# Edge halves a round later, wide logarithms for two more chunks, adding stores last, and five edge halves on GpSimd

## The chip, the cores and the metric

The kernel runs on the 8 cores of one Trainium2 chip. Each core takes two of the sixteen images and never talks to the others. The metric is the device time in microseconds of the slowest core. The profile is of one execution, taken on its slowest core (core 3).

## The reference

```python
_gn(v): group normalisation over (H, W, C/32), 32 groups
# layer 0
x = x + conv_ref(_gn(x), weights)     # 1x1 products, a vertical shift per channel, gates from the mean
# layer 1: window sums along W (5) and along the channels (20)
s   = box_sum(v, 2, 5)                # v = _gn(x)
num = box_sum(s * s, 3, 20)
d   = box_sum(box_sum(v * v, 2, 5), 3, 20)
x = x + nan_to_num(num / (d * norm))  # norm: how many pixels a window has
```

x is (16, 56, 56, 384) in float32.

## The kernel before

Channels lie on the partitions (3 tiles of 128), pixels in the free dimension. An image is cut into 7 chunks of 8 rows (448 pixels). For each image layer 0 is one folded product: `project:c.n` is 16 matmuls for chunk c and channel tile n, and `keep:c.n` (ScalarE) writes the sum as x1 with its statistics. Layer 1 on a chunk goes so:

- `window:c` (VectorE, three scans, L1207) sums x1 over 5 pixels, `fix:c` (L1217) mends the windows cut by the border;
- `square:c` (ScalarE, L902) squares the normalised x1, `energy:c` (VectorE, three scans, L1230, and L1238) sums these squares; `ssq:c` (ScalarE, L914) squares the window sums;
- `low:c` (VectorE, L1249, first image only) takes the low halves of the squared sums in bf16;
- `edges:c` copies the 38 channel rows that neighbouring tiles need into an `edge` buffer (four DMAs, L643; for the second image two from SyncE and two from GpSimd), and `edge:c` (VectorE, L1259) takes their low halves;
- TensorE sums over 20 channels: `tile:c.n` does denominator and numerator of one channel tile with two alternating PSUM banks for the denominator; `dens:c` and `nums:c` do three tiles at once with three banks (`ps_dens`), which share a bank with the projections. L1322, L1323 and L1327 are products with the tile's own channels, L1332 those with the edge rows;
- the reciprocal is exp(-log): in `tile` on ScalarE by tile (L928, L931), in `logs:c` for three tiles at once (L948, L951), and by tile again for the very last chunk (L941, L944); `quotient:c.n` (L1266) or `ratio:c` (L1278) multiplies on VectorE;
- GpSimd issues a DMA that adds the ratio to the x1 already stored in HBM (L753, L762). The last chunk is added on VectorE (L1282) and stored by SyncE.

All engines walk one list of words, each taking the words that concern it, in order: an engine's queue is the list. `ROUND_BOTH` holds the second image's projections with the first image's windows, one round a chunk c: tiles of c, windows of c+2, projection of c+2. `ROUND_LAST` is what is left of the first image and then the second image's windows; `word@1` or `@2` says for which image a word is where it isn't the round's own. `done` counts chunks over both images, 0 to 13. Buffers for sums and edges alternate; the ratio has three buffers (`ratios`), each free when its adding DMA has landed (`s_acc`).

Of the kernel before, what the change touches and what calls it, by code (L numbers as in the profile page):

```python
# [155 lines left out]
def build(nc, g, at, xP, whT, whsT, wcT, w_p, w_r1, w_r2, vecs, blob, ones, outP):  # L156
# [26 lines left out]
    END = CHUNKS - 1  # L183
    EDGES, EDGE_N = edge_rows(C)
# [7 lines left out]
    with ctx:  # L192
# [313 lines left out]
        s_ep = [sem(f"edges_copied_by_pool{b}") for b in range(2)]  # L506
        s_el = sem("edges_low_written")
# [8 lines left out]
        s_last = sem("last_out_stored")  # L516

        def wait(eng, s, value):
# [39 lines left out]
        BY_CHUNK = ("low", "square", "window", "fix", "ssq", "energy", "edges", "edge", "tile", "quotient", "dens", "nums", "logs", "ratio")  # L558
# [72 lines left out]
        def copy_edges(eng, i, c, rows, copied):  # L631
# [7 lines left out]
            wait(eng, s_el, done - 1)  # L639
# [7 lines left out]
        def _(sp):  # L647
# [28 lines left out]
            def do(it, i):  # L676
# [20 lines left out]
                elif what == "ratio" and c == CHUNKS - 1:  # L697
# [21 lines left out]
        def _(pool):  # L719
# [10 lines left out]
            def do(it, i):  # L730
# [17 lines left out]
                elif what == "quotient" and n == KT - 1:  # L748
# [4 lines left out]
                    pool.dma_start(out_v[i - 1, c], ratio(done), accum_op=ALU.add).then_inc(s_acc[done % len(ratios)], 16)  # L753
                elif what == "edges" and i == B:

                    copy_edges(pool, i, c, EDGES[1::2], s_ep)
                elif what == "ratio" and c < CHUNKS - 1:

                    done = CHUNKS * (i - 1) + c
                    pool.wait_ge(s_st[c], 16 * i)  # L760
                    pool.wait_ge(s_rat, GM + KT * (c + 1))
                    pool.dma_start(out_v[i - 1, c], ratio(done), accum_op=ALU.add).then_inc(s_acc[done % len(ratios)], 16)  # L762
                elif what == "read" and i < 0:

                    if c in BY_POOL:
                        pool.wait_ge(s_hi, c + 1)
                        nc.gpsimd.tensor_tensor(x_chunk(0, READS[0][c], 1), first_x[c], x_chunk(0, READS[0][c], 0),
                                                ALU.subtract).then_inc(s_pl, 1)
                elif what == "gate" and i < 0:
# [17 lines left out]
        def _(act):  # L787
# [8 lines left out]
            def do(it, i):  # L796
# [120 lines left out]
                elif what == "tile":  # L917
# [10 lines left out]
                    nc.scalar.activation(r, pixels(ps_den[m % 2][:, 0:CPX]), ACT.Ln, bias=tinyc[:, :],  # L928
# [4 lines left out]
                elif what == "logs":  # L933
# [3 lines left out]
                    if c == CHUNKS - 1:  # L937
                        for n in range(KT):
                            r = ratio_tile(done, n)
                            act.wait_ge(s_den, KT * done + n + 1)  # L940
                            nc.scalar.activation(r, pixels(ps_dens[:, n, 0:CPX]), ACT.Ln, bias=tinyc[:, :],  # L941
                                                 scale=float(WINDOW_W)).then_inc(s_ln, 1)
                            act.wait_ge(s_ln, GM + c + n + 1)
# [6 lines left out]
                    act.wait_ge(s_ln, GM + c + 1)  # L950
# [12 lines left out]
        def _(dve):  # L963
# [36 lines left out]
            def do(it, i):  # L1000
# [250 lines left out]
                elif what == "edge":  # L1251
# [16 lines left out]
                elif what == "ratio":  # L1268

                    done = CHUNKS * (i - 1) + c  # L1270
                    dve.wait_ge(s_num, KT * (done + 1 if c < CHUNKS - 1 else done))
                    dve.wait_ge(s_rec, GM + c + (1 if c < CHUNKS - 1 else 0))
                    for n in range(KT):
                        if c == CHUNKS - 1:
                            dve.wait_ge(s_num, KT * done + n + 1)
                            dve.wait_ge(s_rec, GM + c + n + 1)
# [3 lines left out]
                        if c == CHUNKS - 1:  # L1280
                            dve.wait_ge(s_rat, GM + KT * c + n + 1)
# [5 lines left out]
        def _(pe):  # L1287
# [18 lines left out]
            def bank(done, n, q):  # L1306
                if q:
                    return (ps_dens[:, n, :] if done >= CHUNKS else ps_den[(KT * done + n) % 2])[:, 0:CPX]
                return ps_num[n][:, 0:CPX]

            def own_channels(done, n, q):

                m = KT * done + n
                if done < CHUNKS and q:

                    wait(pe, s_ln, m - 1)
                elif done < CHUNKS:
# [33 lines left out]
            def do(it, i):  # L1351
# [85 lines left out]
                elif what == "tile":  # L1437
                    done = CHUNKS * (i - 1) + c
                    if n == 0:
# [11 lines left out]
                        pe.wait_ge(s_el, done + 1)  # L1451
# [3 lines left out]
                elif what == "dens":  # L1455
# [3 lines left out]
                    if c == 0:  # L1459

                        pe.wait_ge(s_me, GM * B)
                    pe.wait_ge(s_ln, GM + c)
                    for n in range(KT):
                        own_channels(done, n, 1)
# [58 lines left out]
```

## Time and profile before

| what | value |
|---|---|
| median of 3 runs | 324.6 us (323.76 to 325.21) |
| profiled execution | 307.44 us, span of its slowest core 305.6 us |
| TensorE busy | 257.7 us, 84% of the span |
| VectorE busy | 226.2 us, 74% |
| ScalarE busy | 198.5 us, 65% |
| GpSimd busy | 78.2 us, 26% |
| HBM | 13.46 MB read, 19.45 MB written |

Busy shares are means over stages with different limits. In the rows PE is TensorE, DVE VectorE, ACT ScalarE, POOL GpSimd and SP SyncE; what stands in square brackets behind a row is how long its engine was idle before it and what ended that.

### The profile page before, as it was taken

To read this page: it belongs to the slowest core of one execution; us is meant where nothing else is said; L and a number is where in the kernel's file an instruction comes from. 1 tells how busy PE (TensorE), PEld (TensorE's weight loads), DVE (VectorE), ACT (ScalarE), POOL (GpSimd) and SP (SyncE) were. 2 spreads that over 40 slices of the span, in tenths; PEclk is the share of its full clock that TensorE was granted. 3 is DMA by queue.
4 is the path that set the end of the run, shared out by engine and by line. 5 is a ranking of instruction groups with operands and counts; after the bars stand their busy time and mean duration, and the time that the engine had idled before them with its cause. 6 is when DMAs were issued, how large, how long until landed. Compare 5 with 4: busy or idle time off the path is not lost.

```text
span 305.6 us, 4051 instructions; the slowest of 8 cores (301.0 to 305.6 us)
## 1 busy us (share of the span) xinstructions
PE 257.7 (84%) x1260; PEld 135.3 (44%) x1260; DVE 226.2 (74%) x445; ACT 198.5 (65%) x386; POOL 78.2 (26%) x133
## 2 busy tenths in 40 slices
PE   0087999899999999999999997987958678899960
PEld 0065566455555556645545443543523323444420
DVE  2668459558755836567989798989978869999760
ACT  3534243575656667559887768686677978999540
POOL 5934700033120316301232210411020214232210
PEclk9999559999999997999999999999997999999995
DMA  7999920557988163491347567266700639778793
GB/s 220 279 314 279 179 74 6 180 133 189 230 240 254 53 212 95 167 290 46 97 138 155 131 128 196 17 141 136 195 9 11 79 59 174 131 123 125 123 149 114
DMA packets 25138, 44.85 MB, mean 147 GB/s; under 512 B 5850, under 2 KB 19640, under 8 KB 25117
## 3 DMA queue, kind: packets, MB, share of 16 engines
q1 hardware_dynamic: 20109, 33.53, 37.8%
q0 software_dynamic: 5008, 11.07, 23.8%
q8 instruction: 10, 0.16, 0.3%
q14 instruction: 11, 0.09, 0.1%
HBM read 13.46 MB, written 19.45 MB: 108 GB/s over the span
## 4 chain that ended last, share of the span: by engine, by line
PE 29%; DVE 27%; issue 16%; DMA 11%; SPq 9%; ACT 5%; POOL 1%; DVEq 0%; ACTq 0%; POOLq 0%
PE ps_md L1434 21%; DVE sums L1230 7%; DMA stg<-in_xP 5%; SPq L643 4%; DMA edge<-sums 4%; DVE sums L1207 3%; DMA sh<-hl 2%; DVE hl L1230 2%; SPq L591 2%; PE ps_p L1377 2%; SPq L649 2%; DVE w L1266 1%; PE ps_md L1338 1%; DVE xin L1278 1%; DVE edge L1259 1%
## 5 line engine op out<-in xcount | busy, mean ns | idle before, releaser
L1434 PE MATMUL ps_md<-hl,w 128*128 128x448 f16 (+1 forms) x378 | 80.0, 356 | 1.4 <-DVE w L1165 1.4
L1434 PE MATMUL ps_md<-sh,w 128*128 128x448 f16 (+3 forms) x294 | 63.5, 355 | 2.0 <-ACT x L887 2.0
L591 POOL DMA_DIRECT2D sh<-hl x84 | 40.4, 492 | 90.3 <-PE ps_md L1434 74.9
L1434 PEld LDWEIGHTS ps_md<-hl,w 128*128 128x128 f16 x378 | 37.0, 99 | 38.0 <-DVE w L1165 2.7
L1434 PEld LDWEIGHTS ps_md<-sh,w 128*128 128x128 f16 (+1 forms) x294 | 28.5, 98 | 28.9 <-ACT x L887 2.6
L887 ACT ACTIVATE x<-ps_md,yb 128x448 f32<-128x448 f32 x42 | 26.4, 628 | 21.8 <-PE ps_md L1434 16.1
L1327 PE MATMUL ps_md<-sums,cst 128*128 128x448 f32 x60 | 27.6, 564 | 5.1 <-ACT stg L928 3.1
L1010 DVE BATCH_NORM_STATS2 st<-xin 128x6 f32<-128x448 f32 x27 | 15.1, 614 | 15.3 <-DMA xin<-in_xP 15.3
L1230 DVE TENSOR_TENSOR_SCAN sums<-xq 128x464 f32<-128x464 f32 x24 | 25.2, 1105 | 0.4 <-ACT xq L902 0.4
L892 ACT ACTIVATE squared<-x 128x448 bf16<-128x448 f32 x42 | 24.2, 577 | 1.3
L902 ACT ACTIVATE xq<-x,nb,rs 128x448 f32<-128x448 f32 x30 | 20.5, 747 | 0.0
L1207 DVE TENSOR_TENSOR_SCAN sums<-x 128x464 f32<-128x464 f32 x18 | 18.9, 1106 | 0.1
L914 ACT ACTIVATE sums<-sums,nb,rs 128x464 f32<-128x464 f32 x18 | 12.6, 762 | 8.5 <-DVE sums L1217 8.5
L1302 PE MATMUL ps_nums<-x 128*128 128x96 f32 x18 | 4.2, 427 | 16.5 <-DMA x<-in_w_r 16.5
L1259 DVE TENSOR_TENSOR edge<-edge 64x928 bf16<-64x928 f32 x10 | 12.0, 1196 | 7.3 <-DMA edge<-sums 7.2
L1327 PEld LDWEIGHTS ps_md<-sums,cst 128*128 128x128 f32 x60 | 11.2, 194 | 11.9 <-ACT stg L928 4.0
L1327 PE MATMUL ps_nums<-hl,cst 128*128 128x448 f32 x24 | 10.3, 552 | 4.2 <-DVE stg L1266 1.9
L868 ACT CAST hl<-xin 128x1344 f16<-128x1344 f32 x6 | 7.9, 1309 | 8.5 <-DMA xin<-in_xP 8.5
L1402 PE MATMUL ps_nums<-arena,xin 128*128 128x384 f16 (+1 forms) x72 | 12.6, 327 | 0.0
L1207 DVE TENSOR_TENSOR_SCAN arena<-x 128x464 f32<-128x464 f32 x12 | 12.5, 1103 | 0.0
L1327 PE MATMUL ps_nums<-sums,cst 128*128 128x448 f32 x24 | 10.2, 548 | 1.9 <-DVE stg L1278 1.2
L1327 PE MATMUL ps_md<-hl,cst 128*128 128x448 f32 x24 | 10.2, 546 | 1.4 <-ACT stg L928 1.3
(203 smaller groups left out, 448.6 us busy)
## 6 DMA issues: line engine op xcount, KB each, us to landing
out_xP<-x SPq DMA_DIRECT2D x13, 703.5 KB, 5.1
xin<-in_xP SPq DMA_DIRECT2D x9, 672.0 KB, 6.6
sh<-hl SPq DMA_DIRECT2D x84, 56.0 KB, 2.5
out_xP<-w POOLq DMA_DIRECT2D x5, 703.5 KB, 7.4
out_xP<-xin POOLq DMA_DIRECT2D x4, 703.5 KB, 7.3
out_xP<-stg POOLq DMA_DIRECT2D x4, 703.5 KB, 7.1
sums<-in_xP SPq DMA_DIRECT2D x4, 672.0 KB, 12.9
hl<-stg SPq DMA_DIRECT2D x3, 672.0 KB, 7.4
```

What stands on the lines that cost most here:

```text
L591: eng.dma_start(sh[row:row + EACH, SLOT[c], parts, 2:2 + CPX], hl[place:P:SHIFT_PERIOD, tiles, src_parts, a:a + CPX]).then_inc(ready[SLOT[ ...
L887: nc.scalar.activation(x1_rows(n, c), pixels(ps_m[m % 2][:, a:a + CPX]), ACT.Identity, bias=yb[:, n:n + 1], scale=1.0 / WS, accum_out=st1[ ...
L892: nc.scalar.activation(pixels(squared[:, :]), x1_rows(n, c), ACT.Square, accum_out=st1[:, n, 1, c:c + 1]).then_inc(s_st1, 1)
L902: nc.scalar.activation(rows_of(squares(done)[:, kt, :], LEAD), x1_rows(kt, c), ACT.Square, bias=nb1[:, kt:kt + 1], scale=rs1[:, kt:kt + 1] ...
L914: ins = nc.scalar.activation(buffer(done)[0][:, 0, kt, :], window_sums(done)[:, kt, :], ACT.Square, bias=nb5[:, kt:kt + 1], scale=rs1[:, k ...
L1010: ins = nc.vector.bn_stats(st0[:, kt, d, :], src[:, kt, :])
L1207: nc.vector.tensor_tensor_scan(window_sums(done)[:, kt, :], x1[:, c, kt, LEAD:ROW], x1[:, c, kt, 0:SLAB], 0.0, ALU.add, ALU.subtract).then ...
L1230: nc.vector.tensor_tensor_scan(buffer(done)[0][:, 1, kt, :], squares(done)[:, kt, LEAD:ROW], squares(done)[:, kt, 0:SLAB], 0.0, ALU.add, A ...
L1259: nc.vector.tensor_tensor(high(down), up, high(up), ALU.subtract).then_inc(s_el, 1)
L1327: nc.tensor.matmul(bank(done, n, q), k("band32"), windows(S[:, q, n, :]), start=True, stop=False)
L1402: last = nc.tensor.matmul(fold_ps[c % len(fold_ps)][0:rows_n, 0:C], left[:, t, lp, kt * P:kt * P + rows_n], wp16[:, t, rp, :], start=(e == ...
L1434: last = nc.tensor.matmul(ps_m[m % 2][:, 0:CPX + e], w16[0:k_rows, i, f, wpart, n * P:(n + 1) * P], rhs, start=(t == 0), stop=(t == len(te ...
```

## The change

1. The edge half of chunk c+1 of the first image moves from the end of round c-1 to behind quotient c in round c. Fix stands directly behind its window and ahead of the square and the quotients; the squared sums (`ssq`) stand behind the second keep.
2. Chunks 5 and 6 of the first image (`WIDE = 5`) are taken in the wide form, `dens`, `nums`, `logs`, `ratio`, instead of by tile. For the last chunk of all, the denominators have banks of their own (two of them free), and the products of two tiles (`ahead:6`) are issued before the numerators of the chunk before.
3. The adding stores get a word of their own, `add:c`, placed behind the copies of edges (and of shifted rows) in GpSimd's queue.
4. `edge:c` of the second image's chunks 1 to 5 is a GpSimd instruction (`by_pool`, done 8 to 12) with a semaphore of its own, `s_elp`; chunks 0 and 6 stay on VectorE.

```diff
+        def by_pool(done):
+            return CHUNKS < done < LAST          # LAST = CHUNKS * B - 1, WIDE = END - 1
+        def low_ready(eng, done):
+            if by_pool(done):
+                eng.wait_ge(s_elp, done - CHUNKS)
+            else:
+                eng.wait_ge(s_el, min(done, CHUNKS + 1) + 1)
+        def den_bank(done, n):
+            if done == LAST:
+                return (ps_m[0], ps_p, ps_m[1])[n][:, 0:CPX]
+            return (ps_dens[:, n, :] if done >= WIDE else ps_den[(KT * done + n) % 2])[:, 0:CPX]
...
-            "edges:1 low:1 window:0@2 project:1.0 keep:1.0 project:1.1 keep:1.1 project:1.2 keep:1.2 window:1@2 edge:1",
+            "edges:1 low:1 window:0@2 project:1.0 keep:1.0 project:1.1 keep:1.1 project:1.2 keep:1.2 window:1@2",
         ) + tuple(
-            f"tile:{c}.0 tile:{c}.1 tile:{c}.2 window:{c + 2} square:{c + 2} quotient:{c}.0 quotient:{c}.1 quotient:{c}.2 "
-            f"project:{c + 2}.0 keep:{c + 2}.0 fix:{c + 2} ssq:{c + 2} project:{c + 2}.1 energy:{c + 2} keep:{c + 2}.1 "
-            f"edges:{c + 2} project:{c + 2}.2 keep:{c + 2}.2 "
-            + f"low:{c + 2} " + (f"window:{END} square:{END} " if c == END - 3 else "")
-            + f"window:{c + 2}@2 edge:{c + 2}" for c in range(END - 2)) + (
-            f"project:{END}.0 keep:{END}.0 fix:{END} ssq:{END} project:{END}.1 energy:{END} keep:{END}.1 edges:{END} "
-            f"project:{END}.2 keep:{END}.2",)
+            f"tile:{c}.0 tile:{c}.1 tile:{c}.2 window:{c + 2} fix:{c + 2} square:{c + 2} quotient:{c}.0 quotient:{c}.1 "
+            f"quotient:{c}.2 edge:{c + 1} project:{c + 2}.0 keep:{c + 2}.0 project:{c + 2}.1 keep:{c + 2}.1 ssq:{c + 2} energy:{c + 2} "
+            f"edges:{c + 2} project:{c + 2}.2 keep:{c + 2}.2 add:{c} low:{c + 2} "
+            + (f"window:{c + 2}@2" if c < END - 3 else f"window:{END} fix:{END} square:{END}")
+            for c in range(END - 2)) + (
+            f"project:{END}.0 keep:{END}.0 energy:{END} project:{END}.1 keep:{END}.1 ssq:{END} window:{END - 1}@2 "
+            f"project:{END}.2 keep:{END}.2 edge:{END - 1} edges:{END}",)
         A, Z = END - 2, END - 1
         ROUND_LAST = (
             f"moments1 tile:{A}.0@1 quotient:{A}.0@1 tile:{A}.1@1 gather norm1 fix:0 square:0 quotient:{A}.1@1 "
-            f"tile:{A}.2@1 ssq:0 energy:0 edge:{END}@1 quotient:{A}.2@1 edges:0 tile:{Z}.0@1 square:1 fix:1 "
-            f"tile:{Z}.1@1 quotient:{Z}.0@1 window:{END} quotient:{Z}.1@1 tile:{Z}.2@1 edge:0 quotient:{Z}.2@1 ssq:1 "
-            f"energy:1 edges:1 tile:{END}.0@1 quotient:{END}.0@1 tile:{END}.1@1 quotient:{END}.1@1 tile:{END}.2@1 "
-            f"quotient:{END}.2@1 fix:2 square:2",
-        ) + tuple(f"dens:{c} nums:{c} logs:{c} energy:{c + 2} edge:{c + 1} ssq:{c + 2} edges:{c + 2} ratio:{c} "
+            f"tile:{A}.2@1 ssq:0 energy:0 edges:0 quotient:{A}.2@1 edge:{END}@1 add:{A}@1 dens:{Z}@1 nums:{Z}@1 square:1 "
+            f"logs:{Z}@1 fix:1 window:{END} ratio:{Z}@1 edge:0 ssq:1 energy:1 edges:1 add:{Z}@1 dens:{END}@1 nums:{END}@1 "
+            f"logs:{END}@1 ratio:{END}@1 add:{END}@1 fix:2 square:2",
+        ) + tuple(f"dens:{c} " + (f"ahead:{END} " if c == END - 1 else "")
+                  + f"nums:{c} logs:{c} energy:{c + 2} edge:{c + 1} ssq:{c + 2} edges:{c + 2} ratio:{c} add:{c} "
                   f"fix:{c + 3} square:{c + 3}" for c in range(CHUNKS))
...
+                elif what == "add" and CHUNKS * (i - 1) + c < LAST:
                     done = CHUNKS * (i - 1) + c
                     pool.wait_ge(s_rat, KT * (done + 1))
                     pool.wait_ge(s_st[c], 16 * i)
                     pool.dma_start(out_v[i - 1, c], ratio(done), accum_op=ALU.add).then_inc(s_acc[done % len(ratios)], 16)
...
+                elif what == "edge" and by_pool(CHUNKS * (i - 1) + c):
...
+                    up, down = (buffer(done)[1][a:a + LOWROW, :, :].rearrange("p q n -> p (q n)") for a in (0, LOWROW))
+                    nc.gpsimd.tensor_tensor(high(down), up, high(up), ALU.subtract).then_inc(s_elp, 1)
...
+                    else:
+                        low_ready(pe, done)
+                        for n in range(KT - 1):
+                            near_channels(done, n, 1)
+                        pe.wait_ge(s_ln, logged(done, 0))
+                        own_channels(done, KT - 1, 1)
+                        near_channels(done, KT - 1, 1)
+                elif what == "ahead":
+                    pe.wait_ge(s_tap, LAST + 1)
+                    for n in range(KT - 1):
+                        own_channels(LAST, n, 1)
```

## Rows read from the trace of the kernel before

**Rows 1.** Windows by stage: busy us (x instructions) of each engine, PEclk, DMA share, GB/s.

```profile
152.40:222.30 69.90, 65.04 (x314) 32.36 (x313) 64.43 (x81) 50.21 (x107) 13.06 (x23) 1.00 0.61 138
222.30:253.20 30.90, 21.71 (x72) 9.04 (x70) 24.24 (x52) 25.35 (x47) 5.67 (x8) 0.94 0.31 46
253.20:292.40 39.20, 35.56 (x108) 16.63 (x109) 35.81 (x60) 33.42 (x39) 12.14 (x18) 1.00 0.83 136
292.40:305.60 13.20, 3.23 (x11) 1.40 (x9) 3.58 (x6) 3.42 (x6) 0.67 (x1) 0.71 0.64 122
```

**Rows 2.** Timeline of VectorE, edge halves in the first stretch: start us, us.

```profile
157.33 1.20 DVE L1259 TENSOR_TENSOR edge<-edge 64x928 bf16<-64x928 f32 x1 [0.78 <-DMA edge<-sums]
...
173.73 1.19 DVE L1259 TENSOR_TENSOR edge<-edge 64x928 bf16<-64x928 f32 x1 [2.19 <-DMA edge<-sums]
...
188.88 1.20 DVE L1259 TENSOR_TENSOR edge<-edge 64x928 bf16<-64x928 f32 x1 [0.96 <-DMA edge<-sums]
...
204.34 1.20 DVE L1259 TENSOR_TENSOR edge<-edge 64x928 bf16<-64x928 f32 x1 [1.25 <-DMA edge<-sums]
```

**Rows 3.** Timeline of ScalarE and TensorE in the same stretch.

```profile
179.95 2.10 ACT L914 ACTIVATE sums<-sums,nb,rs 128x464 f32<-128x464 f32 x3 [2.28 <-DVE sums L1217]
...
185.26 1.02 PE L1327 MATMUL ps_md<-sums,cst 128*128 128x448 f32 x2 [1.76 <-ACT stg L928]
```

**Rows 4.** Timeline of VectorE in the joint.

```profile
227.98 0.20 DVE L1171 TENSOR_REDUCE mp<-st 128x6 f32<-128x42 f32 x1 [1.37 <-ACT squared L892]
...
246.70 1.19 DVE L1259 TENSOR_TENSOR sh<-sh 64x928 bf16<-64x928 f32 x1 [3.74 <-DMA sh<-hl]
...
251.88 1.68 DVE L1266 SCALAR_TENSOR_TENSOR w<-ps_nums,w 128x448 f32<-128x448 f32 x3
```

**Rows 5.** Timeline of GpSimd in the joint, and landing of its edge copies.

```profile
238.89 0.86 POOL L753 DMA_DIRECT2D out_xP<-xin  x1 [14.13 <-DVE xin L1266]
239.66 1.29 POOL L643 DMA_DIRECT2D sh<-hl  x2
...
DMA to landing us min/median/max: 2.8/3.0/6.5
```

**Rows 6.** Timeline of TensorE: the same f32 pair before and after idleness.

```profile
224.02 0.92 PE L1327 MATMUL ps_md<-sums,cst 128*128 128x448 f32 x2
...
231.59 1.64 PE L1327 MATMUL ps_md<-sums,cst 128*128 128x448 f32 x2
```

**Rows 7.** Timeline of ScalarE, one round of the third stretch and the next's start.

```profile
266.39 1.39 ACT L948 ACTIVATE w<-ps_md,tinyc 128x1344 f32<-128x1344 f32 x1
...
269.04 2.09 ACT L914 ACTIVATE hl<-stg,nb,rs 128x464 f32<-128x464 f32 x3
...
271.04 2.05 ACT L902 ACTIVATE xq<-x,nb,rs 128x448 f32<-128x448 f32 x3
...
273.00 1.39 ACT L948 ACTIVATE xin<-ps_md,tinyc 128x1344 f32<-128x1344 f32 x1
```

**Rows 8.** Timeline of VectorE in that round.

```profile
266.93 3.15 DVE L1230 TENSOR_TENSOR_SCAN hl<-sh 128x464 f32<-128x464 f32 x3
...
270.46 1.21 DVE L1259 TENSOR_TENSOR sh<-sh 64x928 bf16<-64x928 f32 x1
...
271.70 1.69 DVE L1278 SCALAR_TENSOR_TENSOR w<-ps_nums,w 128x448 f32<-128x448 f32 x3
```

**Rows 9.** GpSimd's subtractions (ns min/median/max), and landing of its adding stores (us).

```profile
L767 POOL TENSOR_TENSOR hl<-xin,hl x2: 2720/2724/2729, 6.8 to 9.5; 128x1344 f16<-128x1344 f32 x2
...
DMA to landing us min/median/max: 7.2/7.4/8.6
```

**Rows 10.** Timeline at the end: the last squares of sums, edge half and adds.

```profile
282.27 2.09 ACT L914 ACTIVATE sums<-hl,nb,rs 128x464 f32<-128x464 f32 x3
...
288.61 1.19 DVE L1259 TENSOR_TENSOR edge<-edge 64x928 bf16<-64x928 f32 x1 [2.00 <-DMA edge<-sums]
...
296.96 0.63 DVE L1282 TENSOR_TENSOR xin<-xin,x 128x448 f32<-128x448 f32 x1
```

More of the change, by code:

```diff
@@ L551, in build @@
             f"moments1 tile:{A}.0@1 quotient:{A}.0@1 tile:{A}.1@1 gather norm1 fix:0 square:0 quotient:{A}.1@1 "
-            f"tile:{A}.2@1 ssq:0 energy:0 edge:{END}@1 quotient:{A}.2@1 edges:0 tile:{Z}.0@1 square:1 fix:1 "
-            f"tile:{Z}.1@1 quotient:{Z}.0@1 window:{END} quotient:{Z}.1@1 tile:{Z}.2@1 edge:0 quotient:{Z}.2@1 ssq:1 "
-            f"energy:1 edges:1 tile:{END}.0@1 quotient:{END}.0@1 tile:{END}.1@1 quotient:{END}.1@1 tile:{END}.2@1 "
-            f"quotient:{END}.2@1 fix:2 square:2",
-        ) + tuple(f"dens:{c} nums:{c} logs:{c} energy:{c + 2} edge:{c + 1} ssq:{c + 2} edges:{c + 2} ratio:{c} "
+            f"tile:{A}.2@1 ssq:0 energy:0 edges:0 quotient:{A}.2@1 edge:{END}@1 add:{A}@1 dens:{Z}@1 nums:{Z}@1 square:1 "
[3 more added lines that the diff above has]
+                  + f"nums:{c} logs:{c} energy:{c + 2} edge:{c + 1} ssq:{c + 2} edges:{c + 2} ratio:{c} add:{c} "
                   f"fix:{c + 3} square:{c + 3}" for c in range(CHUNKS))
-        BY_CHUNK = ("low", "square", "window", "fix", "ssq", "energy", "edges", "edge", "tile", "quotient", "dens", "nums", "logs", "ratio")
+        BY_CHUNK = ("add", "ahead", "low", "square", "window", "fix", "ssq", "energy", "edges", "edge", "tile", "quotient", "dens", "nums", "logs", "ratio")
         def items(words, i):
@@ L637, in copy_edges @@
                 eng.wait_ge(s_zero, 3 + 1)
-            wait(eng, s_el, done - 1)
+            if done > 1:
+                low_ready(eng, done - 2)
             eng.wait_ge(s_sq, done + 1)
@@ L696, in do @@
                     copy_edges(sp, i, c, EDGES if i < B else EDGES[0::2], s_e)
-                elif what == "ratio" and c == CHUNKS - 1:
+                elif what == "ratio" and CHUNKS * (i - 1) + c == LAST:
                     for kt in range(KT):
@@ L747, in do @@
                         clear_pads(r, s_rz)
-                elif what == "quotient" and n == KT - 1:
+                elif what == "edges" and i == B:
+                    copy_edges(pool, i, c, EDGES[1::2], s_ep)
+                elif what == "add" and CHUNKS * (i - 1) + c < LAST:
                     done = CHUNKS * (i - 1) + c
@@ L752, in do @@
                     pool.wait_ge(s_st[c], 16 * i)
[L753 to L761, printed above, removed]
                     pool.dma_start(out_v[i - 1, c], ratio(done), accum_op=ALU.add).then_inc(s_acc[done % len(ratios)], 16)
@@ L768, in do @@
                                                 ALU.subtract).then_inc(s_pl, 1)
+                elif what == "edge" and by_pool(CHUNKS * (i - 1) + c):
+                    done = CHUNKS * (i - 1) + c
+                    both = [d for d in range(done % 2, done + 1, 2)]
+                    later = [d for d in both if d >= CHUNKS]
+                    pool.wait_ge(s_e[done % 2], 16 * (len(EDGES) * (len(both) - len(later)) + len(EDGES[0::2]) * len(later)))
+                    wait(pool, s_ep[done % 2], 16 * len(EDGES[1::2]) * len(later))
+                    up, down = (buffer(done)[1][a:a + LOWROW, :, :].rearrange("p q n -> p (q n)") for a in (0, LOWROW))
+                    nc.gpsimd.tensor_tensor(high(down), up, high(up), ALU.subtract).then_inc(s_elp, 1)
                 elif what == "gate" and i < 0:
@@ L1250, in do @@
                                             ALU.subtract).then_inc(s_lo, 1)
-                elif what == "edge":
+                elif what == "edge" and not by_pool(CHUNKS * (i - 1) + c):
                     done = CHUNKS * (i - 1) + c
@@ L1458, in do @@
                     pe.wait_ge(s_tap, done + 1)
-                    if c == 0:
+                    if done == WIDE:
                         pe.wait_ge(s_me, GM * B)
-                    pe.wait_ge(s_ln, GM + c)
-                    for n in range(KT):
-                        own_channels(done, n, 1)
-                    pe.wait_ge(s_el, done + 1)
-                    for n in range(KT):
-                        near_channels(done, n, 1)
+                    if done < LAST:
+                        pe.wait_ge(s_ln, logged(done, 0))
+                        for n in range(KT):
+                            own_channels(done, n, 1)
+                        low_ready(pe, done)
+                        for n in range(KT):
+                            near_channels(done, n, 1)
+                    else:
+                        low_ready(pe, done)
+                        for n in range(KT - 1):
+                            near_channels(done, n, 1)
+                        pe.wait_ge(s_ln, logged(done, 0))
+                        own_channels(done, KT - 1, 1)
[4 more added lines that the diff above has]
+                        own_channels(LAST, n, 1)
                 elif what == "nums":
```

45 lines of the change are left out of this document (26 added, 19 removed).

## The prediction, before the changed kernel was run

> **What bounds the kernel now.** I read the table of stages first [rows 1]. Four stretches matter: 152.4 to 222.3 us, where the second image is projected while the first image's windows are taken; 222.3 to 253.2, the joint between the images; 253.2 to 292.4, the second image's windows alone; and the drain. The profiled execution took 307.44 us with a span of 305.6; the median of the runs shown is 324.6, or 17.2 more. Nothing in the profile says where those lie, so I sum against the profiled execution and carry the difference to the median unscaled. A measurement of this kernel can tell about 0.5%, here 1.6 us.
>
> In the first stretch TensorE is busy 65.0 of 69.9 us and VectorE 64.4 [rows 1], so the order of waits decides. The timeline of VectorE shows it: four times it stands idle ahead of an edge half until the copies of the edge rows have landed [rows 2]. From the end of one such half to the end of the next is 16.39 us, then 15.16, then 15.46. The work between two of them is about 14.1 us (scans of x1 3.1, quotients 1.6, fix 0.2, energy 3.4, low 1.5, next window 3.1, edge 1.2), and the rest is the wait: 2.19, 0.96 and 1.25, together 4.40. VectorE's lateness is passed on: ScalarE's squares of the sums wait 2.3 us for the fix that stands behind the quotients, and TensorE then waits 1.76 us for a logarithm that is queued behind those squares [rows 3]. So VectorE's chain sets this stretch. TensorE is close behind: it has 65.0 us of work in these 69.9 [rows 1], so the stretch can't be shortened by more than 4.9 us.
>
> In the joint the moments begin at 227.98, after 1.37 us of waiting for ScalarE, and the quotients of chunk 6 start at 251.88 [rows 4]. The largest hole is 3.74 us at 246.70: the edge half of the second image's chunk 0 waits for its copies. GpSimd issued them at 239.66, 0.77 us behind an adding store, and they took 6.5 us where the median of these copies is 3.0 [rows 5].
>
> In the third stretch a round takes 6.61 us. ScalarE is what has no gap in it: logarithm and exponential, squares of sums, squares of x1, and again, starts 266.39 and 273.00 [rows 7]. VectorE's round has no gap either [rows 8], with the 1.2 us edge half in it; so the two engines are equally full, and TensorE is 35.6 of 39.2 us busy [rows 1]. That is the point on which the main item of this change turns.
>
> **Edge halves a round later, fix ahead of the quotients.** Nothing is added; the order changes. Edge c+1 now stands behind quotient c, some 19 us after its round's window began; the copies can be issued 10 us after that begin and before took under 6.5 us to issue and land, so the wait of 4.40 goes with about 3 us to spare. The first window of the rounds can start when TensorE has finished chunk 0's numerators, 157.5, instead of 158.56: 1.0 more. Against it, fix follows directly on the scans it reads and low on ScalarE's squares, which stand a place later (behind keep c.1); I charge 0.25 a round, three rounds, which is the sum of the overlaps lost between neighbours in the rows. The stretch's last part, from window 5 on, holds one edge half more than before (1.2), and its wait of 1.37 us for ScalarE goes, because keep 6.2 ends near 219 by my walk and VectorE arrives near 223. Sum: 1.0 + 4.4 - 0.75 - 1.2 + 1.37 = 4.8; the moments begin at 223.2 instead of 227.98, **4.8 us** earlier. The stores that add move behind GpSimd's copies of the shifted rows: the row copies gain, and the store is needed only three chunks later, where there are 40 us.
>
> **Wide logs for chunks 5 and 6 of the first image.** Each replaces six instructions of 128x448 by two of 128x1344; three pairs of 0.62 and 0.58 us, overlapped a little, take 3.4 us, and one wide pair 2.65, 266.39 to 269.04 [rows 7]. So 1.6 us leave ScalarE. But in the joint VectorE is the fuller one: from moments to the end of the last quotients I add fix 0.2, energy 3.4, edge 1.2, window 3.1, quotients 1.6, edge 1.2, energy 3.4, quotients 1.6 and some 6 us of moments and normalisation. The wide form itself is therefore worth nothing in the sum; if it had no cover it would still be a gain of 1.6. What does count is that GpSimd issues edges:0 ahead of the adding store: then the copies should land in 3.0 us, at about 236, and edge 0 comes at 238. The hole of 3.74 goes. There is a cost: TensorE now stands idle about 9 us before the wide denominators of chunk 5, except for two short pieces. Before, after 3.4 us of idleness, the same f32 pair took 1.64 us instead of 0.92 [rows 6]; at that rate the 2.8 us of denominators take about 2 us longer, of which 0.75 is not covered by the window scan. Waits of the reordered quotients cost another 0.35. The joint: 3.74 - 0.75 - 0.35 = **2.65 us**.
>
> **The edge halves of chunks 1 to 5 on GpSimd.** Taken off VectorE: 5 x 1.2 us [rows 8]. Off the path: nothing of it, since ScalarE's round of 6.61 has no edge in it. VectorE goes down to 5.4 us a round. The trace has no such operation on GpSimd. Its nearest is the subtraction of 128x1344 at 2.72 us [rows 9], 2.03 ns an element, so 928 elements are 1.9 us; the bounds are 1.2 (VectorE's own time) and 2.7 (that row whole). I take 1.9. Its chain per chunk: two copies issued and landed 3.6 us from the first issue, then 1.9, 5.5 in all, under 6.61; the next copies stand behind it in the queue and are free. The adding store, put last, waits for nothing new in steady state but is late at the start of the stretch: add 5 is queued behind edges 1, which waits for energy 1, and lands 7.4 us later [rows 9]; the logarithms of chunk 8 reuse its buffer and wait 0.85 us. Add 6 follows at once, and the next edge copies on that queue land behind both, at about 255, which the logarithm just tolerates.
>
> How much of GpSimd's 1.9 us does VectorE feel? Below: nothing; above: all of it. In the spare 1.2 us of VectorE's round the middle disappears; I take nothing and keep 0.7 x 5 = 3.5 us for the range. No subtraction of GpSimd in this trace runs beside a two-input VectorE operation, so the trace says neither. The Trainium skill (SBUF — State Buffer, Who interferes with whom) says that a VectorE instruction with two SBUF inputs and a GpSimd instruction that reads SBUF exclude each other, the later waiting for the whole of the earlier. No row here confirms it; it speaks against this edit, since the scans have two SBUF inputs, and it is the second rival below.
>
> **The end.** The two denominators issued ahead take TensorE's work out of the last chunk, and the last ratio no longer waits there. But the last edge half needs the squares of the last sums, which end at 284.36, and its copies: VectorE got to it at 288.61, 4.25 us later [rows 10]. Behind it stand ratio 5, then numerators. From the end of chunk 6's quotients to the last add was 44.1 us; by my walk (logs 0 0.4 us before that end, 7.1 after it, then 6.61 three times, 4.65 for the last logs and squares, 4.25, 1.2, 1.7, 1.45, 3.7) it is 43.9: **0.2 us** gained. The final stores are unchanged, from the last add to the span's end.
>
> Sum: 4.8 + 2.65 + 0.2 = 7.7 us. 307.44 - 7.7 = 299.7; carried over, 324.6 - 7.7 = **316.9 us**.
>
> **The rivals.**
> - *The forecast* (0.40): 316.9, own range 314.5 to 319.
> - *More of it* (0.12): no slow start of TensorE, no lost overlaps, last chunk earlier: 2.5 us more, 314.4, down to 312.5.
> - *GpSimd holds VectorE up* (0.20): VectorE's round is 5.4 + 1.9 = 7.3, 0.7 more than ScalarE's, five times: 3.5 lost, 320.4. For it: both read the same memory. Against: the spare 1.2 us, and quotients that read PSUM. The Trainium skill's rule above gives this case.
> - *ScalarE becomes the wait of the first stretch* (0.13): the squares of sums stand between keep 1 and keep 2, and the first logarithm of the next round is ready within 0.1 us of need. A slip of 1 us a round takes away 3 to 4 of the 4.8: 320.5.
> - *GpSimd sets the pace, slower than before* (0.10): if copies, landing and subtraction exceed 6.61 us, the stretch runs at their sum. It decides from 6.61 + 7.7 / 5 = 8.2 us a round, for instance copies that land as at 239.66 (6.5 us, behind the store ahead of them) plus 0.6 and 1.9, 9.0: 5 x 2.4 = 12 lost, 329. For it: the bunched stores. Against: in the steady rounds copies landed in 3.0.
> - *No measurable difference* (0.05): the waits move to the keeps, 324.
>
> Faster by over 0.5%: 0.40 + 0.12 + 0.20 + 0.13 less what of the rivals falls short, 0.80. Within 0.5%: 0.10. Slower: 0.10. The range leaves out half of the best case and the two worst: 313.0 to 322.5.
>
> **What would show it.** In the first stretch: no wait of VectorE for edge copies, rounds of 14.2 to 14.5 us, moments near 223. In the joint: no hole ahead of edge 0. In the third: ScalarE without a gap at 6.6, VectorE with one of about 1 us, GpSimd's subtraction near 1.9 us, scans still 1.1. Scans above 1.1, or a subtraction well above 1.9, show the hold-up; a round above 6.7 on all engines shows GpSimd's pace. I am wrong if TensorE, not VectorE, holds the first stretch, or if the joint finds a new hole at the wide logarithms.

## The result and the profile after

| | before | changed |
|---|---|---|
| median of 13 runs each, us | 325.21 (306.84 to 327.21) | 310.66 (308.32 to 332.54) |
| ratio to the kernel before [95% interval] | | 1.0084 [1.0046, 1.0121] |
| profiled execution, us (span) | 307.44 (305.6) | 310.08 (308.1) |

The medians can't be set against each other, because in part of the executions, most of those of the kernel before, one die or both ran at a lower granted clock; the ratio, and every time of a run given below, leave these out. By it the changed kernel is 0.8% slower. The forecast was 7.7 us faster, and the profiled executions differ by 2.64 us the other way. The trace of the changed kernel is of its slowest core, core 2.

Three moments divide the way to the end: the start of `moments`, the end of the last quotient or ratio of chunk 6, the end of the last add.

| | before | forecast | changed |
|---|---|---|---|
| moments start, us | 227.98 | 223.2 | 227.47 |
| from there to the end of chunk 6's ratio | 25.6 | 22.85 | 23.9 |
| from there to the end of the last add | 44.0 | 43.9 | 49.6 |

The prediction set the second of these moments 0.1 us early (44.1 us from there to the last add), and its 22.85 and 43.9 go by that. The misses are 4.3, 1.0 and 5.7 us, together 11.0. From the last add to the end of the span the changed kernel needs 7.1 us and the kernel before 8.0, so that the spans miss the forecast by 10.2; between the cores of the kernel before this last part goes from 6.7 to 8.9, so the 0.9 is no gain of the change. First the windows of the changed kernel, with the columns of [rows 1].

```profile
152.40:222.30 69.90, 64.42 (x298) 31.75 (x296) 68.35 (x88) 50.74 (x107) 13.17 (x23) 0.95 0.56 138
222.30:251.30 29.00, 24.85 (x88) 11.35 (x86) 21.30 (x46) 23.89 (x39) 5.17 (x7) 0.88 0.22 35
251.30:294.00 42.70, 37.24 (x103) 17.13 (x103) 34.49 (x52) 33.88 (x39) 22.14 (x23) 0.92 0.79 124
```

In the first stretch VectorE is now busy 68.4 of 69.9 us, but TensorE's granted clock fell from 1.00 to 0.95, and in the third from 1.00 to 0.92. VectorE's timeline answers to [rows 2, 4]:

```profile
177.02 1.20 DVE L1289 TENSOR_TENSOR edge<-edge 64x928 bf16<-64x928 f32 x1
...
191.39 1.20 DVE L1289 TENSOR_TENSOR edge<-edge 64x928 bf16<-64x928 f32 x1
...
221.97 1.19 DVE L1289 TENSOR_TENSOR edge<-edge 64x928 bf16<-64x928 f32 x1
...
227.47 0.20 DVE L1201 TENSOR_REDUCE mp<-st 128x6 f32<-128x42 f32 x1 [4.31 <-ACT squared L922]
...
236.77 1.19 DVE L1289 TENSOR_TENSOR sh<-sh 64x928 bf16<-64x928 f32 x1
...
243.28 1.69 DVE L1309 SCALAR_TENSOR_TENSOR stg<-ps_nums,stg 128x448 f32<-128x448 f32 x3 [1.89 <-ACT stg L981]
...
249.66 1.68 DVE L1309 SCALAR_TENSOR_TENSOR w<-ps_nums,w 128x448 f32<-128x448 f32 x3
```

The waits for edge copies are gone, rounds are 14.37 us, and edge half 5 ends at 223.16: VectorE is ready for the moments where the forecast had them. Then it waits 4.31 us for ScalarE's last statistics. The hole ahead of edge half 0 is gone too. TensorE's timeline shows where the 4.31 us come from, and what happens later:

```profile
204.78 1.49 PE L1464 MATMUL ps_md<-sh,w 128*128 128x448 f16 x7
206.12 1.87 PE L1464 MATMUL ps_md<-hl,w 128*128 128x448 f16 x9
213.47 2.77 PE L1464 MATMUL ps_md<-sh,w 128*128 128x448 f16 x7 [5.48 <-issue]
216.03 3.56 PE L1464 MATMUL ps_md<-hl,w 128*128 128x448 f16 x9
...
267.88 1.30 PE L1362 MATMUL ps_md<-edge,one 102*128 102x448 bf16 x3 [3.04 <-POOL edge L798]
268.98 4.68 PE L1357 MATMUL ps_nums<-sums,cst 128*128 128x448 f32 x6
```

Ahead of `project:6.0` TensorE was idle for 5.48 us and then ran the same 16 matmuls at half clock (2.77 and 3.56 us where the preceding ones took 1.49 and 1.87; granted clock 0.50 from 213.4 to 219.4). The releaser "issue" hides the cause; it is in the queues that issue the shifted rows of chunk 6. SyncE's queue, first in the kernel before, then in the changed one:

```profile
202.00 6.23 SPq L591 DMA_DIRECT2D sh<-hl  x10
...
196.22 3.30 SPq L670 DMA_DIRECT2D edge<-sums  x4
199.62 8.80 SPq L617 DMA_DIRECT2D sh<-hl  x10
```

and its issues of shifted rows (ns min/median/max) with their landing:

```profile
L617 SPq DMA_DIRECT2D sh<-hl x10: 592/596/2526, 199.6 to 207.5; - x10
DMA to landing us min/median/max: 2.0/2.8/5.9
```

Ten issues took 8.80 us instead of 6.23, and the longest of them, the first at 199.62, took 2.5. That row landed after 5.4 us, those issued from 203.1 to 204.3 after 2.3 to 2.5, and the last three, issued at 206.3, 206.9 and 207.5, after 5.0 to 5.9 again. The last lands just ahead of 213.47, when TensorE starts. GpSimd's timeline shows what was beside them, and then the third stretch, to be read against [rows 5]:

```profile
197.70 0.95 POOL L783 DMA_DIRECT2D out_xP<-stg  x1
206.03 0.87 POOL L783 DMA_DIRECT2D out_xP<-w  x1 [7.38 <-DVE w L1296]
...
237.84 1.22 POOL L670 DMA_DIRECT2D sh<-hl  x2 [10.00 <-ACT hl L944]
...
250.40 1.14 POOL L670 DMA_DIRECT2D edge<-sums  x2 [10.37 <-DVE sums L1268]
251.50 1.02 POOL L783 DMA_DIRECT2D out_xP<-stg  x1
252.11 1.31 POOL L783 DMA_DIRECT2D out_xP<-w  x1
254.18 1.99 POOL L798 TENSOR_TENSOR edge<-edge 64x928 bf16<-64x928 f32 x1 [0.76 <-DMA edge<-sums]
257.06 1.23 POOL L670 DMA_DIRECT2D edge<-sums  x2 [0.89 <-DVE sums L1268]
...
266.10 1.73 POOL L798 TENSOR_TENSOR edge<-edge 64x928 bf16<-64x928 f32 x1 [6.81 <-DMA edge<-sums]
```

The adding store of chunk 2 was issued at 197.70, 1.9 us ahead of SyncE's rows. The store of chunk 3 follows at 206.03, 6.4 us behind the first row. Ten rows that take 6.2 us are out by then; here three were still to come, and it is these that landed late. From 208.0 to 213.4 the DMA engines were 98% busy. So the delay has two steps: a store ahead of the rows stretches their issue, and the last rows then fall behind the next store. All eight cores show it: TensorE is idle for 5.1 to 6.7 us there. At 251.50 and 252.11 two stores follow each other, since add 5 had waited behind `edges:1` (10.37 us). The copies issued at 257.06 release GpSimd only at 266.10, 9.0 us later. ScalarE's logarithms, against the even 6.61 of [rows 7]:

```profile
251.19 1.39 ACT L978 ACTIVATE xin<-ps_md,tinyc 128x1344 f32<-128x1344 f32 x1 [1.32 <-PE ps_md L1362]
260.82 1.39 ACT L978 ACTIVATE stg<-ps_md,tinyc 128x1344 f32<-128x1344 f32 x1 [2.92 <-DMA out_xP<-stg]
269.29 1.39 ACT L978 ACTIVATE w<-ps_md,tinyc 128x1344 f32<-128x1344 f32 x1 [1.77 <-PE ps_md L1362]
```

Two rounds take 9.63 and 8.47 us, and the next one 8.23. The landing of edge copies (L670) and of adding stores (L783, us min/median/max, from 192 to 292 us), against [rows 5, 9]:

```profile
DMA to landing us min/median/max: 2.1/2.4/8.4
DMA to landing us min/median/max: 6.4/7.4/13.3
```

### The profile page after: what moved, and what is told of

Same layout as the page of the kernel before. It is cut to its first block, busy times and chain, and to the rows that moved or that the text cites. A ratio compares the mean times of both kernels' runs of the same rounds, so it can differ in the third digit from the quotient of the medians.

```text
span 308.1 us, 4038 instructions; the slowest of 8 cores (299.4 to 308.1 us)
## 1 busy us (share of the span) xinstructions
PE 261.5 (85%) x1260; PEld 136.8 (44%) x1260; DVE 228.0 (74%) x440; ACT 198.3 (64%) x378; POOL 88.3 (29%) x138
## 4 chain that ended last, share of the span: by engine, by line
PE 60%; DVE 10%; ACT 9%; DMA 8%; issue 6%; SPq 3%; POOL 1%; DVEq 0%; POOLq 0%; ACTq 0%
PE ps_md L1464 40%; PE ps_md L1357 5%; DMA stg<-in_xP 4%; DMA edge<-sums 4%; PE ps_nums L1432 3%; SPq L676 2%; DVE sums L1260 2%; ACT sums L944 2%; PE ps_nums L1357 2%; PE ps_md L1362 2%; PE ps_md L1368 1%; PE ps_p L1407 1%; ACT sh L932 1%; PE ps_nums L1362 1%; PE ps_p L1397 1%
## 5 line engine op out<-in xcount | busy, mean ns | idle before, releaser
L1464 PE MATMUL ps_md<-hl,w 128*128 128x448 f16 (+1 forms) x378 | 81.5, 362 | 0.6 <-DVE w L1195 0.6
L1464 PE MATMUL ps_md<-sh,w 128*128 128x448 f16 (+3 forms) x294 | 64.7, 360 | 5.5 <-issue 5.5
L1260 DVE TENSOR_TENSOR_SCAN sums<-xq 128x464 f32<-128x464 f32 x24 | 26.7, 1169 | 0.6 <-ACT xq L932 0.4
L1432 PE MATMUL ps_nums<-arena,xin 128*128 128x384 f16 (+1 forms) x72 | 14.2, 356 | 0.9 <-DVE xin L1159 0.9
L1362 PE MATMUL ps_md<-edge,one 102*128 102x448 bf16 x29 | 10.3, 405 | 3.8 <-POOL edge L798 3.0
L1357 PE MATMUL ps_nums<-sums,cst 128*128 128x448 f32 x24 | 12.4, 648 | 0.8 <-DVE xin L1309 0.6
L1333 PEld LDWEIGHTS ps_nums<-x 128*128 128x128 f32 x18 | 3.9, 330 | 17.1 <-DMA x<-in_w_r 17.1
L1289 DVE TENSOR_TENSOR edge<-edge 64x928 bf16<-64x928 f32 x7 | 8.3, 1192 | 3.4 <-DMA edge<-sums 3.2
## 6 DMA issues: line engine op xcount, KB each, us to landing
out_xP<-x SPq DMA_DIRECT2D x13, 703.5 KB, 4.3
out_xP<-w POOLq DMA_DIRECT2D x5, 703.5 KB, 7.1
out_xP<-xin POOLq DMA_DIRECT2D x4, 703.5 KB, 7.2
out_xP<-stg POOLq DMA_DIRECT2D x4, 703.5 KB, 7.8
```

The source lines that it names most:

```text
L1260: nc.vector.tensor_tensor_scan(buffer(done)[0][:, 1, kt, :], squares(done)[:, kt, LEAD:ROW], squares(done)[:, kt, 0:SLAB], 0.0, ALU.add, A ...
L1357: nc.tensor.matmul(bank(done, n, q), k("band32"), windows(S[:, q, n, :]), start=True, stop=False)
L1362: nc.tensor.matmul(bank(done, n, q), k16(f"edge{n}")[0:EDGE_K, :], windows(high(edges[0:EDGE_K, q, :])), start=False, stop=True).then_inc( ...
L1432: last = nc.tensor.matmul(fold_ps[c % len(fold_ps)][0:rows_n, 0:C], left[:, t, lp, kt * P:kt * P + rows_n], wp16[:, t, rp, :], start=(e == ...
L1464: last = nc.tensor.matmul(ps_m[m % 2][:, 0:CPX + e], w16[0:k_rows, i, f, wpart, n * P:(n + 1) * P], rhs, start=(t == 0), stop=(t == len(te ...
```

## The experiments

The theory after reading this: both losses come from the one part called "adding stores last". Rivals: the order on SyncE (edge copies of chunk 4 ahead of the rows), the edge halves on GpSimd, the wide form. Each edit is against the changed kernel, unless said otherwise.

**1. Shifted rows of chunk 6 ahead of the edge copies.**

```diff
-            f"edges:{c + 2} project:{c + 2}.2 keep:{c + 2}.2 add:{c} low:{c + 2} "
+            + (f"project:{c + 2}.2 edges:{c + 2} " if c == END - 4 else f"edges:{c + 2} project:{c + 2}.2 ")
+            + f"keep:{c + 2}.2 add:{c} low:{c + 2} "
```

> One word moved against the changed kernel: SyncE issues the copies of shifted rows for chunk 6 (10 DMAs) ahead of the edge copies of chunk 4, which wait for energy 4. In the changed kernel TensorE stood idle 5.5 us ahead of project 6.0 and then ran its next 16 matmuls in 5.9 us instead of 3.0. Theory A, those shifted rows are late because SyncE's queue holds them behind the edge copies: the idle time goes, TensorE keeps its full clock, the moments begin at 223 instead of 227.5, ratio to the kernel before 0.99 to 0.998. Theory B, they are late because the adding store of chunk 2 now runs beside them on the DMA engines: the ten issues still take 8.8 us, more than 3 us of the idle time stays, ratio 1.003 to 1.009. Theory C, nothing of the first stretch reaches the end because the third stretch is bound elsewhere: the moments come earlier and the ratio stays at 1.008.

Ratio to before 0.9999 [0.9974, 1.0025], so 0.8% below the changed kernel and in none of the three ranges expected. On core 4 the ten issues still took 8.36 us, but they began earlier, all were out ahead of the store of chunk 3, and TensorE's idle time fell to 1.97 us, ended by ScalarE. In its place a wait of VectorE for the edge copies of chunk 4 came (2.06 us). The order hides part of a slowness that has another cause.

**2. Add 5 right behind ratio 5.**

```diff
-            ... ratio:{Z}@1 edge:0 ssq:1 energy:1 edges:1 add:{Z}@1 dens:{END}@1 ...
+            ... ratio:{Z}@1 add:{Z}@1 edge:0 ssq:1 energy:1 edges:1 dens:{END}@1 ...
```

> One word moved against the changed kernel: GpSimd issues the adding store of the first image's chunk 5 right behind its ratio, ahead of the second image's edge copies of chunk 1, instead of behind them. In the changed kernel stores 5 and 6 were issued 0.6 us apart at 251.5, the logarithm of chunk 8 waited 2.9 us for store 5, and the next edge copies on GpSimd's queue took 9 us to land. Theory A, the two bunched stores are the cause of the slow rounds 9.6 and 8.5 us: these become 7.0 or less, the third stretch is 4 to 5 us shorter, ratio 0.993 to 0.998. Theory B, the rounds are long because GpSimd's subtraction and VectorE's scans hold each other up: copies land in 3 us but the rounds stay above 7.5, ratio 1.003 to 1.008.

0.9934 [0.9907, 0.996], 1.5% below the changed kernel. VectorE's ratios on core 3 of this kernel, with TensorE's start of `project:6.0`:

```profile
253.28 1.67 DVE L1309 SCALAR_TENSOR_TENSOR xin<-ps_nums,xin 128x448 f32<-128x448 f32 x3
259.88 1.67 DVE L1309 SCALAR_TENSOR_TENSOR stg<-ps_nums,stg 128x448 f32<-128x448 f32 x3
...
210.76 2.77 PE L1464 MATMUL ps_md<-sh,w 128*128 128x448 f16 x7 [5.24 <-issue]
```

The third stretch is back at 6.6 us a round and the first is unmended: the two losses are separate. Stores now land in 6.3 to 7.7 us and edge copies in 2.2 to 2.8. Core 5 of the same execution shows what the last rows do in the first stretch. Its store of chunk 3 goes out at 205.39, but the ten issues took 6.85 us and the last began at 205.3:

```profile
198.99 6.85 SPq L617 DMA_DIRECT2D sh<-hl  x10
...
207.99 1.49 PE L1464 MATMUL ps_md<-sh,w 128*128 128x448 f16 x7 [0.64 <-issue]
```

No row fell behind the store, the last ones landed in under 3 us, and TensorE was idle for 0.64 us and kept its clock, though the store of chunk 2 stood at the same place, 1.9 us ahead. From quotient 3 to the moments this core took 19.5 us, core 3 23.0. Core 5 of kernel 5 shows the same (7.11 us for the issues, 0.56 us of idleness).

**3. Both edits.**

> Both moved words together. If the two losses are separate and add, the gain over the changed kernel is that of the first run plus that of the second, 8 to 10 us in all, ratio 0.975 to 0.985, near what was forecast for the change. If they share a cause (TensorE's clock), the sum is 2 to 4 us less than the two gains.

Only one time, 302.0 us beside 305.36 to 306.95 of the kernel before, and no interval: 0.984 to 0.989, where 0.975 to 0.985 was expected. Moments at 225.94, the joint 23.2 us, then 43.8 us to the last add, where 43.9 were forecast. VectorE's one wait in the first stretch:

```profile
208.51 1.20 DVE L1290 TENSOR_TENSOR edge<-edge 64x928 bf16<-64x928 f32 x1 [1.90 <-DMA edge<-sums]
```

**4. Both edits, and all edge halves on VectorE** (`by_pool` returns false).

> As the run with both words moved, but all edge halves of the second image on VectorE again (no subtraction on GpSimd in the third stretch). Theory A, GpSimd's subtraction of 1.7 to 2.0 us holds VectorE up whole, more than the 1.2 us that it saves: this is 2 to 4 us faster than the run with both, its scans are 1.10 us each and its small product 0.33 us. Theory B, the hold-up falls into VectorE's spare time: the two are within 1 us. Theory C, GpSimd's part pays as meant: this one is 1 us or more slower than the run with both.

0.988 [0.9855, 0.9904]; the profiled execution took 301.76 us, 0.24 less than kernel 3, with rounds of 6.60.

**5. The changed kernel with all edge halves on VectorE:**

> The changed kernel with one part undone: all edge halves of the second image on VectorE again, no other word moved. Theory A, GpSimd's subtraction is part of what makes the third stretch long (copies behind two bunched stores are followed by a subtraction in a queue, and it holds scans up): the stretch is 2 us or more shorter, ratio to the kernel before 0.997 to 1.003. Theory B, where the subtraction is done makes no difference, as between the two runs with both words moved: ratio 1.006 to 1.010.

1.0043 [1.0007, 1.008], between the two ranges expected. The logarithm of chunk 8 still waits, 3.69 us, for the store, so the loss in the third stretch doesn't come from GpSimd's edge halves. Whether they add to it isn't shown: the intervals of 1.0084 and 1.0043 overlap, and from the end of chunk 6's ratio to the last add the eight cores take 46.7 to 51.1 us here and 46.7 to 50.4 in the changed kernel.

**6. The adding stores of the first stretch behind their quotients again.**

```diff
-            f"quotient:{c}.2 edge:{c + 1} project:{c + 2}.0 ... keep:{c + 2}.2 add:{c} low:{c + 2} "
+            f"quotient:{c}.2 add:{c} edge:{c + 1} project:{c + 2}.0 ... keep:{c + 2}.2 low:{c + 2} "
```

> The changed kernel with the adding stores of the first stretch back behind the third quotient, ahead of GpSimd's copies of shifted rows. Theory B of the first run (the store of chunk 2 slows the ten copies of shifted rows for chunk 6 down): SyncE's ten issues take 6.2 us as before instead of 8.8, TensorE's idle time ahead of project 6.0 falls from 5.5 to 3 us or less, ratio 1.000 to 1.005. Theory A (the queue order alone): the idle time stays above 5 us, ratio 1.006 to 1.010.

0.9931 [0.9897, 0.9964], 1.5% below the changed kernel, more than was expected. SyncE's issues of the same ten copies, in the same queue order behind the edge copies, and ScalarE's logarithm of chunk 8:

```profile
L617 SPq DMA_DIRECT2D sh<-hl x10: 577/580/622, 203.1 to 208.8; - x10
DMA to landing us min/median/max: 2.0/2.3/2.5
...
258.26 1.39 ACT L978 ACTIVATE stg<-ps_md,tinyc 128x1344 f32<-128x1344 f32 x1 [2.91 <-DMA out_xP<-stg]
```

Here the stores are issued at 195.14 and 209.51. The first is now 8 us ahead of the rows; the second stands 6.4 us behind the first row, as in the changed kernel, but the rows are all out. No issue takes longer than 0.62 us, where the longest had taken 2.53, and TensorE's idle time is gone. From the start of quotient 3 to the moments is 19.1 us instead of 23.4 (19.3 in the kernel before), on each of the eight cores. Add 5 is where the change put it, and its wait stands.

**7. Add 5 early, and the edge copies of chunk 4 issued by GpSimd** (with a semaphore of their own), the first stretch's stores left last.

```diff
+                elif what == "edges" and (i, c) == (1, END - 2):
+                    copy_edges(pool, i, c, EDGES, [s_e4, s_e4])
```

> The store of chunk 5 moved forward as in the second run, and the edge copies of chunk 4 issued by GpSimd instead of SyncE, so that neither they nor the shifted rows for chunk 6 wait for each other. In the run with both words moved VectorE waited 1.9 us for the edge copies of chunk 4, because they then stood behind the ten shifted rows. Theory A, that wait was the last loss of the first stretch: it goes, the moments begin near 223, 1.5 to 2.5 us earlier than with both words moved, ratio 0.978 to 0.984. Theory B, TensorE or ScalarE is late next: the moments begin within 0.7 us of that run's, ratio 0.985 to 0.989.

0.9745 [0.9702, 0.9788], lower than expected. Moments 19.15 us behind quotient 3, the joint 22.3, rounds 6.6. Here GpSimd is busy with four edge copies first, so that its store goes out at 204.25, when SyncE's last row is issued (203.0), and the rows wait for no edge copies. One of the ten issues still took 1.42 us, with no store near, and the ten 7.22: GpSimd's small copies at 199.04 to 204.2 may slow them too, by less.

**8. Edit 1, with chunks 5 and 6 tile by tile** (`WIDE = CHUNKS`, adds 5 and 6 behind their last quotients).

> The shifted rows moved forward as in the first run, and chunks 5 and 6 of the first image taken by tile again (WIDE = CHUNKS), each store behind its last quotient, the last chunk and GpSimd's subtraction as in the changed kernel. Theory A, the wide form of these two chunks is worth nothing or costs (TensorE idle ahead of it, then at half its clock, and VectorE waits for the wide logarithm): the joint from the moments to the last quotient of chunk 6 takes 22 to 23 us, no longer than the 23.2 with both words moved, ratio 0.982 to 0.988. Theory B, the wide form pays: the joint takes 24 us or more, ratio 0.990 to 0.996.

0.9772 [0.9719, 0.9825], below both ranges expected. The joint is 21.4 us instead of 23.2 in kernel 3, the rest 44.4 instead of 43.8.

**9. Both placements of the adding stores undone** (edits 2 and 6), all else as changed.

> Both placements of the adding stores undone: in the first stretch each adding store is issued right behind its quotient again, ahead of the copies of shifted rows, and add 5 right behind ratio 5; the rest of the change (edge halves a round later, wide logs, GpSimd's edge halves) stays. Theory (the stores' places cost the whole of the miss): no idle of TensorE ahead of project 6.0, moments of the last first-stretch row 19.1 us behind the start of quotient 3, logarithms 6.6 us apart in the third stretch, last add about 44 us behind the end of ratio 6; ratio to before 0.972 to 0.980. Rival (the places overlap in their effect, or the other parts of the change cost something by themselves): ratio 0.985 or more.

Only one time, 299.26 us beside 305.60 to 307.66 of the kernel before on the same chip, 0.973 to 0.979; no interval. VectorE's timeline on its slowest core:

```profile
223.13 0.20 DVE L1201 TENSOR_REDUCE mp<-st 128x6 f32<-128x42 f32 x1
...
243.84 1.68 DVE L1309 SCALAR_TENSOR_TENSOR w<-ps_nums,w 128x448 f32<-128x448 f32 x3
...
250.46 1.67 DVE L1309 SCALAR_TENSOR_TENSOR xin<-ps_nums,xin 128x448 f32<-128x448 f32 x3
...
255.46 1.68 DVE L1268 TENSOR_TENSOR hl<-hl,cst 128x48 f32<-128x48 f32 x2
257.06 1.68 DVE L1309 SCALAR_TENSOR_TENSOR stg<-ps_nums,stg 128x448 f32<-128x448 f32 x3
...
288.62 0.63 DVE L1313 TENSOR_TENSOR xin<-xin,x 128x448 f32<-128x448 f32 x1
```

Moments at 223.13 (forecast 223.2), joint 22.4 (22.85), the rest 43.7 (43.9). GpSimd's timeline beside it, and the landing of edge copies and of stores:

```profile
245.82 0.97 POOL L783 DMA_DIRECT2D out_xP<-w  x1
...
254.87 2.09 POOL L798 TENSOR_TENSOR edge<-edge 64x928 bf16<-64x928 f32 x1 [1.47 <-DMA edge<-sums]
...
DMA to landing us min/median/max: 2.3/2.7/2.9
DMA to landing us min/median/max: 7.3/7.7/9.2
```

**10. Kernel 9's stores, with chunks 5 and 6 tile by tile.**

> The same first stretch as the kernel with both placements undone, but logarithm and exponential of chunks 5 and 6 taken tile by tile again, with their adding stores behind their last quotients. Theory (the wide form costs the joint 1 to 2 us): 0.4% to 0.6% below the kernel with both placements undone, ratio to before 0.968 to 0.975, the joint about 21.4 us. Rival (the wide form is neutral once the stores are in their old places): within 0.2% of that kernel.

0.9752 [0.9694, 0.981]. The joint is 21.4 us, 1.0 less than in kernel 9, but the rest is 44.3, 0.6 more; the three times, 298.91 to 299.83, enclose kernel 9's one. With the stores back, the wide form makes no difference that shows.

**11. Kernel 9 with all edge halves on VectorE.**

> The kernel with both placements undone and the second image's edge halves of all chunks on VectorE. Theory (the GpSimd part is neutral, since ScalarE's round of 6.6 us sets the third stretch either way): within 0.3% of the kernel with both placements undone. Rival (GpSimd's hold on VectorE costs): 0.5% or more below it. Second rival (VectorE's relief is worth something): 0.5% or more above it.

0.9764 [0.9703, 0.9825]; 298.92 to 301.09 us beside kernel 9's 299.26. No difference shows, against that one time.

**12. The kernel before, with GpSimd's edge halves alone.**

> The kernel before with one part of the change alone: the second image's edge halves of chunks 1 to 5 by GpSimd. Theory (neutral): ratio 0.997 to 1.003; pairs of VectorE's taps product that overlap GpSimd's operation take about 1.7 us for two instead of 0.33, rounds still 6.6 us. Rival (GpSimd's hold on VectorE costs when it is not covered): ratio over 1.01.

1.0007 [0.9965, 1.0048]. Neutral, and shown with an interval. The long pairs of taps didn't come, they stayed at 0.33 us: GpSimd's 1.73 us fell beside the ratios and the small fixes, whose pairs took up to 1.03 us.

## Why the prediction was wrong

- **First stretch, 4.8 us forecast.** The order of the edge halves did what was said: no wait for copies, rounds of 14.37 us, VectorE ready at 223.16. The failed step is "the stores that add move behind GpSimd's copies of the shifted rows: the row copies gain". SyncE's row copies lost. The same word order that frees GpSimd's queue puts the store beside SyncE's ten copies for the same projection, which the prediction left out: their issue took 8.8 instead of 6.2 us, the last three fell behind the next store, and TensorE, called "close behind", stood idle for 5.5. With it fell "keep 6.2 ends near 219 by my walk": ScalarE's last statistics ended at 227.4 (in kernel 9 at 219.2), and the 1.37 us counted as saved became 4.31. Kernel 6 takes away only the stores' place in this stretch and gives the 4.3 us back. The prediction's own sign of being wrong, that TensorE and not VectorE holds the first stretch, came true.
- **Joint, 2.65 us forecast.** The hole of 3.74 went as said, and the slow denominators took 4.82 us where 4.8 were estimated. The mis-sized term is "of which 0.75 is not covered by the window scan": `ratio:5` waited 1.89 us, the new hole at the wide logarithms that the prediction named as a sign of being wrong. TensorE's timelines, of the changed kernel and of kernel 9:

```profile
234.55 4.82 PE L1357 MATMUL ps_md<-sums,cst 128*128 128x448 f32 x6 [3.90 <-ACT xin L958]
...
229.72 4.17 PE L1357 MATMUL ps_md<-sums,cst 128*128 128x448 f32 x6 [2.20 <-ACT xin L958]
```

Where TensorE is held up in the first stretch, ScalarE is late too, and these denominators begin 7.1 us behind the moments instead of 6.6. The rest is how long they run at the lower clock: where they take 4.82 us a joint takes 23.2 to 23.9, where they take 3.5 to 4.5 it takes 22.1 to 22.9. Cores of one kernel differ in this, with the stores back too: in kernel 9 the joint is 22.2 to 22.8 on seven cores and 23.5 on the eighth. What decides it isn't shown. The 3.4 us of idleness that the estimate of 2 us rests on is 3.09 us in the trace, and TensorE had been running for 2.8 us again when the pair of 1.64 us began.
- **Wide form, nothing.** Held, as far as one time against three can tell: kernels 9 and 10 give the same.
- **GpSimd's edge halves, nothing.** Held by kernels 4, 11 and 12. The operation takes 1.73 to 2.2 us (1.9 estimated). But the hold-up exists: in kernel 9 VectorE's pair of small taps takes 1.68 us instead of 0.33 when GpSimd began at 254.87, and waits until it is done. This is the rule that the Trainium skill gives (SBUF — State Buffer, Who interferes with whom), and the trace agrees with it. It costs nothing because its 1.35 us stand where the edge half's 1.2 had stood in VectorE's round, which stays at ScalarE's 6.6; VectorE's gap of about 1 us, which the prediction expected, isn't there. The rival had the mechanism and charged the whole 1.9 us each time.
- **Third stretch, 43.9 us forecast, 49.6 measured.** The failed step is "Add 6 follows at once, and the next edge copies on that queue land behind both, at about 255, which the logarithm just tolerates", with the wait of 0.85 us ahead of it. The logarithm waited 2.92, because the first of the two stores took 9.3 us to land, not 7.4, and the copies issued at 257.06 took 8.4 us. TensorE then waited 3.04 us and ran slowly (4.68 us for 2.49). Kernel 2 moves one word and gets all of it back. The rival "GpSimd sets the pace" named the bunched stores and copies that land late; it had them in every round, and the rounds were long three times (9.63, 8.47, 8.23).
- **Sum.** With both placements undone, kernel 9's span is 297.3 us, 8.3 less than before, where the forecast had 7.7. That isn't the luck of one core, though kernel 9 has only this one execution: between the medians of the eight cores the moments come 4.4 us earlier (4.8 forecast), the joint is 2.7 us shorter (2.65) and the rest 0.3 (0.2). What failed is the price of item 3 of the change, the place of the adding stores.
- **The scale.** Carrying the 17.2 us between the profiled execution and the median over was no help: that difference isn't of the kernel. The median measured, 310.66, lies below 313.0, the lower end of the range, though the kernel is slower.

Of the kernels that ran, 7, 10 and 11 are the fastest with an interval, 2.4 to 2.6% below before. Their intervals overlap, also with that of kernel 8.

## What to carry to other kernels

When a large transfer is moved "last" in one engine's queue, look at what the other queues issue at the new moment, above all small copies that TensorE waits for. Here the store cost nothing 8 us ahead of these copies (kernel 6), nor behind the last of them (kernel 7); 1.9 us ahead of them it cost 4 us. Two of them back to back also make the small copies behind them late. And when a wait on the critical engine is removed, walk the next engine's inputs as carefully, because its own idle time of a few microseconds is paid twice, in the wait and in the clock after it.

## What the runs showed of the hardware

- An adding store of 703.5 KB issued 1.9 us ahead of ten small copies on another queue: the first of their issues took 2.53 us instead of 0.6, and it landed in 5.4 us instead of 2.3. Three copies issued 0.3 to 1.5 us behind the next such store landed in 5.0 to 5.9.
- Two such stores 0.6 us apart: up to 13.3 us to land instead of 9.2, and small copies issued 5 us later on the same queue took 8.4 instead of 2.9, landing at 265.4, when the second store did. Whether they share bandwidth or stand in one queue wasn't told apart.
- VectorE and GpSimd: 0.33 us of small operations became 1.68, and a scan of 1.10 us took up to 2.59, while GpSimd's subtraction ran.
- After 5.48 us of idleness TensorE's matmuls took 1.9 times as long for 6 us, at a granted clock of 0.50, which is 1.2 GHz instead of 2.4.
